# One Exp for both score banks, norm columns of 64, joined gates, and norm factors behind NRM in a transformer block on eight cores

## The edit

One Exp of 1024 columns serves both score banks of a step, which become one PSUM tensor; scores wait once a step for the Exp that frees their banks. `LATE_STEP` goes from 12 to 10. The score products contract over 64 rows instead of 48. The norm-factor products have 64 equal columns instead of one, and those of the second norm lose the warmers between them. The warmers go from 15, 5, 3 to 16, 1, 5. Both gates are made at step 3 by one pair of products of 512 columns and one copy. The second norm's factors are computed after `NRM` rather than before the reciprocal. One ScalarE rounding copy of `wqk` moves behind the eviction of unit 0, and at step 3 two maxima go ahead instead of one.

```diff
--- before.py
+++ after.py
@@ -81,7 +81,7 @@
     for s in range(STEPS):
         g, kt = divmod(s, TT)
         order.append(("scores", s))
-        maxima(min(issued[0] + 1, MAXIMA_BY[min(s, len(MAXIMA_BY) - 1)]))
+        maxima(min(issued[0] + (2 if s == 3 else 1), MAXIMA_BY[min(s, len(MAXIMA_BY) - 1)]))
         if s >= 2 and s % 2 == 0:
             order += [("values", s - 2), ("values", s - 1)]
         if kt == 2 and g < G - 1:
@@ -109,14 +109,16 @@
 PRELUDE = (*project(0), ("rows", 0), *project(1), ("rows", 1), *project(2), *project(3), 1, ("rows", 2), 1,
            ("rows", 3), *project(K_MID), *project(Q_MID), ("v", 0), ("v", 1), 2, *project(KQ_LAST), ("place",),
            ("place_rows",), ("max_turn", 0), 1)
-BESIDE = {0: (("take", KQ_LAST), ("v", 2)), 1: (("v", 3),), 3: (("gate", 0),), 7: (("gate", 1),)}
+BESIDE = {0: (("take", KQ_LAST), ("v", 2)), 1: (("v", 3),), 3: (("gates",),)}
 MAXIMA_BY = (7, 8, 8, 10, 11, 12, 12, 14, 15, 16)
 ORDER = attention_order()
 
 
-LATE_STEP = G * QT * PAIRS - TT
-
-WARM_INPUTS, WARM_NORM1, WARM_NORM2 = 15, 5, 3
+LATE_STEP = 10
+
+WARM_INPUTS, WARM_NORM1, WARM_NORM2 = 16, 1, 5
+
+SAME = 64
 
 
 def head_of(g, e, pair):
@@ -156,7 +158,7 @@
         w1, w2, wada = sb("w1", [P, KT, MLP]), sb("w2", [P, FT, C]), sb("wada", [P, KT, 6 * C])
         ident = sb("ident", [P, P])
         tnh, silu = sb("tnh", [P, KT]), sb("silu", [P, KT])
-        silu_wide = sb("silu_wide", [P, KT, P])
+        silu_wide, silu_same = sb("silu_wide", [P, KT, P]), sb("silu_same", [P, KT, SAME])
 
         g_whole, b_whole = sb("g_whole", [P, UNITS]), sb("b_whole", [P, UNITS])
         g_high, b_high = sb("g_high", [P, UNITS]), sb("b_high", [P, UNITS])
@@ -188,7 +190,8 @@
         OS = sb("OS", [P, 2, NQ])
         rden = sb("rden", [P, QT, GH])
         AQ, AT = sb("AQ", [P, QT, C]), sb("AT", [P, KT, NQ])
-        gate1, gate2 = sb("gate1", [P, C]), sb("gate2", [P, C])
+        gates = sb("gates", [P, 2, C])
+        gate1, gate2 = gates[:, 0, :], gates[:, 1, :]
         gbias1, gbias2 = sb("gbias1", [P, C]), sb("gbias2", [P, C])
         wpg = sb("wpg", [P, KT, C])
 
@@ -206,7 +209,8 @@
 
         mx = ps("MX", (P, 4 * N))
         MX = [mx[:, b * N:(b + 1) * N] for b in range(4)]
-        ST = [ps("ST0"), ps("ST1")]
+        st = ps("ST", (P, 2 * N))
+        ST = [st[:, b * N:(b + 1) * N] for b in range(2)]
         W, O = ps("W"), ps("O")
         LATE_BANKS = [*ST, *MX[2:]]
         UNIT_BANKS = [W, ST[0], ST[1], O, W, ST[0], W]
@@ -287,6 +291,9 @@
             columns = ms[:, g % 2, :, :].rearrange("p t (e r) -> p t e r", e=2)
             return columns[:, :, :, half * PAIRS:(half + 1) * PAIRS]
 
+        def both_score_banks(s):
+            return st[:, :] if s < LATE_STEP or s % 2 == 0 else mx[:, 2 * N:4 * N]
+
         def score_bank(u):
             return ST[u % 2] if u < 2 * LATE_STEP else LATE_BANKS[u % 4]
 
@@ -350,14 +357,13 @@
 
         @block.tensor
         def _(pe):
-            def ada_columns(bank, first, part, warm_bank=None):
+            def ada_columns(bank, first, part):
 
                 for c in range(part * KT, (part + 1) * KT):
                     for k in range(KT):
-                        if warm_bank is not None:
-                            keep_warm(1, warm_bank)
-                        mm = pe.matmul(bank[:, c:c + 1], wada[:, k, first * C + c * P:first * C + (c + 1) * P],
-                                       silu[:, k:k + 1], start=(k == 0), stop=(k == KT - 1))
+                        mm = pe.matmul(bank[:, c * SAME:(c + 1) * SAME],
+                                       wada[:, k, first * C + c * P:first * C + (c + 1) * P],
+                                       silu_same[:, k, :], start=(k == 0), stop=(k == KT - 1))
                 return mm
 
             def projection(k, t):
@@ -488,19 +494,18 @@
                         pe.wait_ge(full_ready[KQ_LAST], 1)
                         pe.wait_ge(high_ready[KQ_LAST], 1)
                     values_of(t)
-                if stage == "gate":
-
-                    m = a[0]
+                if stage == "gates":
+
                     pe.wait_ge(silu_ready, 2)
                     pe.wait_ge(ada_rest_in, 16)
-                    pe.wait_ge(max_copied, m + 2)
-                    c0 = (G_MLP if m else G_MSA) * C
-                    products(W[:, 0:C], lambda k: silu_wide[:, k, :],
-                             lambda k: wada[:, k, c0:c0 + C]).then_inc(gate_done, 1)
+                    pe.wait_ge(max_copied, 2)
+                    of_both = wada[:, :, :].rearrange("p k (s c) -> p k s c", c=C)[:, :, G_MSA:G_MLP + 1:G_MLP - G_MSA, :]
+                    products(W[:, :].rearrange("p (s c) -> p s c", s=2), lambda k: silu_wide[:, k, :],
+                             lambda k: of_both[:, k, :, :]).then_inc(gate_done, 1)
                 if stage == "ada":
 
                     for part in range(2):
-                        mm = ada_columns(ADA2_BANK, SH_MLP, part, MX[3])
+                        mm = ada_columns(ADA2_BANK, SH_MLP, part)
                     mm.then_inc(ada_done, 1)
                 if stage == "max_turn":
                     g = a[0]
@@ -525,22 +530,22 @@
                     pe.wait_ge(max_copied, g + 1)
                     for e in range(2):
                         u = 2 * s + e
-                        if u >= 2:
-                            pe.wait_ge(exped, u - 1 if u < 2 * LATE_STEP + 2 else u - 3)
+                        if e == 0 and s >= 1:
+                            pe.wait_ge(exped, s if s < LATE_STEP + 1 else s - 1)
                         if u == 2 * LATE_STEP + 2:
                             pe.wait_ge(maxed, G * QT * PAIRS)
                         for pair in range(PAIRS):
                             bank = score_bank(u)[:, pair * NQ:(pair + 1) * NQ]
                             half = slice(P // 2 * e, P // 2 * (e + 1))
-                            pe.matmul(bank, k_rows(g, e, pair, SPLIT_ROWS)[:, kt * P:(kt + 1) * P],
-                                      q_rows(g, e, pair, SPLIT_ROWS), start=True, stop=False)
+                            pe.matmul(bank, k_rows(g, e, pair, HALF_ROWS)[:, kt * P:(kt + 1) * P],
+                                      q_rows(g, e, pair, HALF_ROWS), start=True, stop=False)
                             mm = pe.matmul(bank, select[half, pair, :], MR[half, g % 2, :], start=False, stop=True)
                         mm.then_inc(scored, 1)
                 if stage == "values":
 
                     s = a[0]
                     g, kt = divmod(s, TT)
-                    pe.wait_ge(exped, 2 * s + 2)
+                    pe.wait_ge(exped, s + 1)
                     if s == 0:
                         pe.wait_ge(ones_ready, 1)
                         pe.wait_ge(v_copied, 3)
@@ -561,7 +566,7 @@
                     if g == 0:
                         pe.wait_ge(gate_raw, 1)
                     elif g == 1:
-                        pe.wait_ge(gate_raw, 2)
+                        pe.wait_ge(max_copied, 3)
                     elif g == 2:
                         pe.wait_ge(max_copied, G)
                     else:
@@ -680,7 +685,6 @@
                                scale=LA[:, 0, 0:1]).then_inc(ht0_ready, 1)
             act.wait_ge(ht0_ready, 2)
             act.activation(HTH[:, 0, 0, :], HT[:, 0, :], ACT.Copy).then_inc(tokens_high, 1)
-            weights(wqk_in, wqk[:, :, HALVED * P:UNITS * P], 0)
             act.wait_ge(cols_ready, 2)
 
             def scaled(dst, u, scale, bias, done):
@@ -700,6 +704,8 @@
                     act.wait_ge(qk_done, UNIT_ORDER.index(u) + 1)
                     scaled(HIGH, u, g_high, b_high, high_ready)
                     scaled(FULL, u, g_whole, b_whole, full_ready)
+                    if u == 0:
+                        weights(wqk_in, wqk[:, :, HALVED * P:UNITS * P], 0)
                 if stage == "place":
                     act.wait_ge(spare_ready, 1)
                     act.wait_ge(placed, 1)
@@ -710,10 +716,9 @@
                                    ACT.Copy).then_inc(act_placed, 1)
                 if stage == "v":
                     copy_values(a[0])
-                if stage == "gate":
-                    m = a[0]
-                    act.wait_ge(gate_done, m + 1)
-                    act.activation((gate1, gate2)[m][:, :], W[:, 0:C], ACT.Copy).then_inc(gate_raw, 1)
+                if stage == "gates":
+                    act.wait_ge(gate_done, 1)
+                    act.activation(gates[:, :, :].rearrange("p s c -> p (s c)"), W[:, :], ACT.Copy).then_inc(gate_raw, 1)
                 if stage == "max_turn":
                     g = a[0]
                     act.wait_ge(max_turned, g + 1)
@@ -726,11 +731,9 @@
                         act.wait_ge(pair_ready, SLOTS // G * 2)
                     if s >= 4:
                         act.wait_ge(valued, s - 3)
-                    for e in range(2):
-                        u = 2 * s + e
-                        act.wait_ge(scored, u + 1)
```

(29 more changed lines are left out.)

## What the kernel has to compute

```python
ada = silu(c) @ w_ada + b_ada
sh_msa, sc_msa, g_msa, sh_mlp, sc_mlp, g_mlp = split(ada, 6)
h = ln(x, ln1_w, ln1_b) * (1 + sc_msa) + sh_msa
x = x + gamma1 * g_msa * attention(h)       # softmax(q k^T / 4) v, then gamma_attn_out * (.. @ w_proj + b_proj)
h = ln(x, ln2_w, ln2_b) * (1 + sc_mlp) + sh_mlp
x = x + gamma2 * g_mlp * (gelu(h @ w_fc1 + b_fc1) @ w_fc2 + b_fc2)
```

## The kernel as it stood

| | |
|---|---|
| median of 3 runs | 94.58 us (91.78 to 95.08) |
| profiled execution | 90.98 us, span of its slowest core 89.2 us |
| busy share of the span | PE 89%, PEld 69%, DVE 52%, ACT 58%, POOL 57% |
| chain that ended last | PE 73%, DVE 10%, DMA 5%, ACT 4% |
| Exp, 512 columns (L732) | 32 instructions, 594 to 600 ns each |
| row maxima (L857) | 16 instructions, 1221 ns each |

### One profiled run, no edit

The page is one execution under the profiler, slowest core; times in us unless marked ns, Lnnn a source line. Parts: engine busy times, 40 slices in busy tenths (PEclk is TensorE's granted clock), DMA queues, the critical chain, the costliest instruction groups (busy, mean ns, idle before and its releaser), DMA issues.

```text
span 89.2 us, 1721 instructions; the slowest of 8 cores (87.7 to 89.2 us)
## 1 busy us (share of the span) xinstructions
PE 79.5 (89%) x596; PEld 61.9 (69%) x596; DVE 46.1 (52%) x102; ACT 51.7 (58%) x101; POOL 51.2 (57%) x100
## 2 busy tenths in 40 slices
PE   2996999999999889998999876999989749999980
PEld 2995999554977667665566634654669629999970
DVE  0548466136959597288848880020243497155230
ACT  5073764488663698667566646697637051598300
POOL 6989965574090019999999999999993000000000
PEclk9999655899999999999999999999999996599999
DMA  1679999999993222220000000000000000000003
GB/s 28 161 155 259 297 333 325 285 285 283 292 299 105 62 59 93 76 83 27 4 0 0 0 7 0 0 0 0 7 0 0 0 0 0 0 0 0 7 0 117
DMA packets 5544, 8.14 MB, mean 91 GB/s; under 512 B 800, under 2 KB 4256, under 8 KB 5536
## 3 DMA queue, kind: packets, MB, share of 16 engines
q1 hardware_dynamic: 5536, 8.03, 30.7%
HBM read 6.59 MB, written 0.26 MB: 77 GB/s over the span
## 4 chain that ended last, share of the span: by engine, by line
PE 73%; DVE 10%; DMA 5%; ACT 4%; SPq 2%; issue 2%
PE O L554 7%; PE MX L619 6%; PE ST L535 6%; DMA wada<-in_w_ada 5%; PE MX L461 5%; PE W L443 4%; PE ST L537 3%; PE ST L433 3%; PE ST L608 3%; PE MX L375 3%; DVE nm L857 3%; PE MX L608 3%; PE W L375 2%; PE W L369 2%; PE MX L364 2%
## 5 line engine op out<-in xcount | busy, mean ns | idle before, releaser
L857 DVE TENSOR_REDUCE nm<-MX 128x2 f32<-128x1024 f32 x16 | 19.0, 1221 | 7.8 <-PE MX L461 7.8
L535 PE MATMUL ST<-QP,KP 48*128 48x256 f32 x56 | 10.2, 324 | 1.3 <-ACT FULL L732 0.8
L535 PEld LDWEIGHTS ST<-QP,KP 48*128 48x128 f32 x56 | 7.4, 185 | 3.7 <-issue 3.5
L375 PE MATMUL W<-ident 128*128 128x128 f32 x40 | 8.1, 390 | 1.6 <-POOL ident L943 1.6
L732 ACT ACTIVATE PB<-ST 128x512 f32<-128x512 f32 x14 | 7.6, 600 | 3.2 <-PE ST L537 3.2
L1001 POOL TENSOR_TENSOR w_low<-FULL,UH 128x256 fp32r<-128x256 f32 x5 | 3.6, 734 | 9.8 <-ACT FULL L688 9.8
L537 PE MATMUL ST<-MR,select 64*128 64x256 f32 x56 | 9.2, 279 | 0.0
L375 PEld LDWEIGHTS W<-ident 128*128 128x128 f32 x40 | 7.8, 302 | 1.6 <-POOL ident L943 1.6
L732 ACT ACTIVATE FULL<-ST 128x512 f32<-128x512 f32 x14 | 7.6, 594 | 2.3 <-PE ST L537 2.3
L537 PEld LDWEIGHTS ST<-MR,select 64*128 64x128 f32 x56 | 7.3, 187 | 0.1
L461 PE MATMUL MX<-KP,QP 64*128 64x512 f32 x32 | 7.0, 432 | 0.3 <-ACT QP L709 0.3
(11 more groups left out here) (209 smaller groups left out, 197.2 us busy)
## 6 DMA issues: line engine op xcount, KB each, us to landing
wada<-in_w_ada SPq DMA_DIRECT2D x1, 1024.0 KB, 11.1
w<-in_w_fc SPq DMA_DIRECT2D x2, 512.0 KB, 15.1
w<-in_w_fc SPq DMA_DIRECT2D x1, 1024.0 KB, 18.9
RW<-in_rows SPq DMA_DIRECT2D x1, 896.0 KB, 13.5
X<-in_x SPq DMA_DIRECT2D x4, 128.0 KB, 2.9
wada<-in_w_ada SPq DMA_DIRECT2D x2, 256.0 KB, 5.2
wqk<-in_w_qk SPq DMA_DIRECT2D x1, 512.0 KB, 7.2
KP<-UH SPq DMA_DIRECT2D x8, 64.0 KB, 2.7
```

Source lines behind the costliest of these rows:

```text
L375: pe.matmul(bank[:, 0:P], ident[:, :], ident[:, :], start=True, stop=True)
L535: pe.matmul(bank, k_rows(g, e, pair, SPLIT_ROWS)[:, kt * P:(kt + 1) * P], q_rows(g, e, pair, SPLIT_ROWS), start=True, stop=False)
L857: dve.tensor_reduce(nm[:, g % 2, t, pair:GH:PAIRS], both, AX.X, ALU.max, negate=True).then_inc(maxed, 1)
```

## Timing with the edit

The changed kernel took 84.79 us in the median of 4 runs (84.59 to 87.86), the kernel before, run beside it, 93.25 us in 4 (91.78 to 95.08).

The account below looks back on a forecast made before the run. TensorE was taken to bound the kernel nearly everywhere. From 91.0 us, gains of 3 + 0 + 2.2 gave about 86; since other executions stood at 91.8 and more, 86.8 us was said, between 83.5 and 90.5.

Parts of the forecast that it names:

- First norm, 3 us of gain: First norm and first projections: full TensorE clock, projection starting near 12.2 us, would gain 4 us in all, counted as 3.
- an allowance for ScalarE: First projections: ScalarE's evictions then press on them, so 3 us of gain was counted instead of 4.
- Four warmers fewer: First norm: four warmers fewer let the first projection start once HT is written; no size of its own.
- Attention, zero: Attention: scores waiting for the whole joined Exp lose 0.5 us, and the joined gates gain it back, so zero.
- the joined gates: Attention: making the gates together gains back the 0.5 us counted as lost to waits for the joined Exp.
- Second norm, 2.2 us: Second norm: without the affine ahead of the reciprocal and eight warmers between products, H2H starts near 70.1 us, 2.2 less.
- The low clock behind it may stay: Behind the second norm: TensorE's low clock of 0.69 may stay; no gain was counted for it.
- The way to the other side: First norm's clock still falls and ten attention steps each idle 0.4 us for banks: about 93.5 us.

## Afterwards

### Why the prediction was right, and where its reasons were not

**The main cause.** The change makes the kernel 7.4 us faster (ratio 0.920, 0.916 to 0.925) because TensorE no longer falls to half clock in three places, and because a run of products at the second norm is shorter. In the profiled execution of before, each of the eight cores fell at the first norm (five of them) or in attention (the other three and one more), and six fell again as the MLP began; no core of the changed kernel does while it has products left to do. Three parts carry it. 64 columns in the first norm's products with warmers 16 and 1, put alone into the kernel before: ratio 0.974. `LATE_STEP` 10 on top of that: 0.946. The second norm's products of 64 columns without warmers between them are the rest: with that norm put back as it was, the changed kernel has 0.948 instead of 0.920. That is 2.6%, 2.8% and 2.8%, together 8.2% where 8.0% were measured; the single ratios are uncertain by 1 to 2%. Those 0.946 and 0.948 belong to two kernels that differ in all the rest of the change and in nothing else, so the rest is about zero, within some 2%.

**First norm, 3 us of gain: right mechanism, size a little off.** The prediction said that products of 64 columns instead of one, with one warmer more ahead of them, would keep the clock, and that the first projection would then start near 12.2 us. It starts at 12.22 instead of 14.54 us, and with one column put back, the warmers left as they are, seven of eight cores fall and the time is 86.99 us, 2.2 more: the added warmer alone does not keep the clock. Idle time does not explain the falls: one core with one column was idle for 0.34 us ahead of the products and fell, one with 64 columns was idle for 1.50 us and did not. The rest of the 3 us was expected from faster first projections, after an allowance for ScalarE. From the first projection to the first maxima it is 5.61 us against 6.17, 0.56 less. The chain of waits goes over ScalarE's evictions there and over a rounding copy of 0.73 us that the change itself moved between them; on cores of the kernel before with the first norm's part alone, where the copy stands ahead, and whose projection starts as late (12.08 to 12.55 us), the same way takes 5.33. The whole part measured 2.4 us when alone.

**Four warmers fewer, said to free the projection: not borne out.** On the slowest core the projection waits for its weights, which land at 12.08 us. TensorE is through with its one warmer at 11.25 us, so that three more at full clock (0.25 us each by core 1 of the kernel before, where five take 1.28) would have fitted in before the weights. On other cores the projection does start earlier, from 11.33 us on, against 11.76 to 11.98 on the three cores that kept the clock before. But the first maxima start at 17.16 us at the earliest, against 17.19 to 17.24 on those three, so nothing of it comes through.

**Attention, zero: this is the step that failed.** The prediction priced the joined Exp, and that part holds: with two Exp again the kernel took 84.60 us, and 84.79 with one, though TensorE waits 2.3 us for Exp in attention with one and 0.8 with two. What cancels this was argued (the joined gates, in the prediction) and not shown. But it gave the move of `LATE_STEP` from 12 to 10, the step from which two more score banks are used, no term. These banks end a stretch of 8 us in which TensorE was busy for 6.4, and with it the half clock that followed on four of eight cores. Added to the kernel with the first norm's part alone they gave 2.6 us, and taken from the changed kernel they cost 0.8. A single core could not show it: the trace that the prediction read was of a core that had fallen earlier, at the first norm, and then went through the same stretch at full clock. The clocks of the other seven would have. Why such a core is spared stays open.

**Second norm, 2.2 us: size right, reason half wrong.** From the last projection to the first hidden tile it is 5.51 us (5.96 on another core) instead of 7.96. The prediction named two reasons, the affine ahead of the reciprocal and the warmers between the products. Put back ahead, the affine costs nothing in the time (84.46 us) and 0.3 to 0.7 us in the trace. The products of one column with eight warmers between them cost 1.74 us; the trace that shows it has two warmers fewer behind the products as well.

**"The low clock behind it may stay": it did not.** Before, the MLP took 13.63 us at a mean clock of 0.87, now 12.14 at 1.00. With the whole second norm put back, three of eight cores fall there again and have spans of 84.8 to 85.7 us, against 83.3 and 83.9 on the two cores at full clock throughout. In the time it costs 3.1 us between the medians and 2.6 by the ratios.

**The price of an Exp.** The Trainium skill's page "ScalarE: Activation LUTs" (What ACT_TABLE_LOAD costs) gives 186 ns and 0.833 ns a column for an activation without pointer operands, by which 512 columns are estimated at 612 ns and 1024 at 1039. The traces have 594 to 600 and about 1026 ns and agree within some 3%: joining saves some 170 ns of ScalarE's time a step, on an engine busy for 60% of the span.

**The sum and the other side.** From 91.0 us the terms led to 86, and 86.8 was said; 84.79 came out. The two terms that were too small, attention and the MLP's clock, outweigh the one that was too large. Between the two profiled executions 6.4 us were gained (90.98 to 84.59), against 5.2 in the sum. In this pair the missing term does not even show, as the core of before had kept its clock in attention (0.17 us of difference). That the time lay within the stated range in spite of a missing term of 2.6 us is partly luck: the range was 7 us wide. The way to the other side did not occur: no core fell at the first norm, and the waits for Exp came to 2.3 us in all, in three waits, against 1.3 before.

Not tried by themselves: the joined gates, the two maxima at step 3, the place of the rounding copy of `wqk` and each count of warmers. The first three are among what was found to be worth about zero together.

### What to carry to other kernels

Before a TensorE-bound kernel on many cores is tuned by its slowest core, read the granted clock of every core in every stage: a fall that one core shows at the start another shows in the middle, and a repair at the start alone buys 2.4 of 7.4 us. Where TensorE's products are thin, try to make them wide rather than put more warmers between them: here 64 columns took hardly longer than one, 1.00 to 1.08 against 1.02 us for eight products. And give every constant in a diff a term of its own in the sum, above all one that says from when on more buffers are used.

### What the runs showed of the hardware

- A busy share of 100% in the profile does not keep the clock. Through products of one column TensorE is recorded busy without a gap (1.30 of 1.30 us, after 0.34 us of idle time), and 0.50 follows; with 64 columns in about the same time the clock stayed full there on all 64 cores traced.
- TensorE fell to half clock after two stretches of 4 us with 3.2 us busy each, and kept the clock with 3.28 us and then 3.92 (core 6 of the changed kernel, 46 to 54 us). The same program falls on some cores and not on others: core 4 of the kernel before had 3.18 and 3.17 us busy in two such stretches and kept it.
- In the changed kernel all four cores of one die stood at 0.81 of the clock from about 22 to 37 us, while the other die kept 1.00. It cost the die about 1 us (spans of 82.2 to 82.8 us against 81.2 to 81.8). The page "TensorE: Matmul & The Clock Gate" of the Trainium skill (Part 1) names a peak-current limit of 13/16 of the clock for a whole die under dense matmuls. The level agrees, the extent does not always: in the kernel with the first norm's part and `LATE_STEP` 10, cores 0 and 1 had a mean of 0.82 from 22 to 38 us and cores 2 and 3 of the same die 1.00, with as much to do.
- One execution took 363.31 us. Two cores had a span of 361 us, with score products of 1128 ns instead of 332, and six had 221, with 559 ns on core 0, while the record of the granted clock said 1.00 throughout.
